# Retention states by two prefix scans per head pair instead of fifteen dependent steps

### Which function is being tuned?

```python
qkv = x @ W_qkv                                   # x is layer-normed; 16 heads of 64
q, k, v = split_heads(...)
pow_ = gamma[:, None, None] ** where(mask, diff, 0)   # decay per head, causal
ret = einsum('bhtd,bhsd->bhts', q, k) * decay
inner = einsum('bhts,bhsd->bhtd', ret, v)
cross = einsum('bhtd,hde->bhte', q, past_kv) * float(nh * hd)
r = inner + cross                                 # then a group norm over heads and time
```

### What does the change do?

Each product K^T V is written with a step of eight elements, so that in a PSUM tile the eight chunks of one state element lie side by side (chunk innermost). A scan, state = data0 * state + data1, then runs over all 512 elements of a tile in one instruction. `gpow`, its data0, holds gamma^128 everywhere except at every eighth place, where a 0 starts a new row. Slot 0 of the second tile carries the last state of the first scan, copied there by VectorE. GpSimd writes `gpow` for the next pair once the scans of the pair are done. ScalarE's casts of `Mf` read with unit step and write with a step of 128 elements. In the waits, `rec` counts 2 for each pair where it counted 15.

```diff
-            Mf = sb(p2, "Mf", [128, 15 * 64], F32)
+            Mf = [sb(p2, f"Mf{i}", [128, 512], F32) for i in range(2)]
...
+            gpow = sb(p2, "gpow", [128, 512], F32)
... GpSimd, in ret(q)
-                    yield
+                    if blk == 2 and q + 1 < 2 * NP:
+                        powers(q + 1)
+                    yield
+            def powers(q):
+                g.wait_ge(s["rec"], q * 2)
+                g.tensor_scalar(out=gpow.ap().rearrange("p (j c) -> p j c", c=8)[:, :, 1:8],
+                                in0=gpow.ap().rearrange("p (j c) -> p j c", c=8)[:, :, 1:8],
+                                scalar1=0.0, scalar2=g128[:, q % NP:q % NP + 1], op0=OP.mult,
+                                op1=OP.add).then_inc(s["gpw"], 1)
... TensorE, in ret(q)
-                        te.wait_ge(s["rec"], q * 15)
+                        te.wait_ge(s["rec"], q * 2)
...
-                            mm = te.matmul(UP[u][hh * 64:hh * 64 + 64, (c % 8) * 64:(c % 8 + 1) * 64],
+                            mm = te.matmul(UP[u].ap().rearrange("p (j c) -> p j c", c=8)[
+                                               hh * 64:hh * 64 + 64, :, c - 7 * u],
... VectorE, in ret(q)
-                for c in range(15):
-                    if c % 8 == 0:
-                        v.wait_ge(s["um"], q * 2 + c // 8 + 1)
-                    u_ = UP[c // 8][:, (c % 8) * 64:(c % 8 + 1) * 64]
-                    if c == 0:
-                        v.tensor_copy(out=Mf[:, 0:64], in_=u_).then_inc(s["rec"], 1)
-                    else:
-                        v.wait_ge(s["rec"], q * 15 + c)
-                        v.scalar_tensor_tensor(out=Mf[:, c * 64:(c + 1) * 64], in0=Mf[:, (c - 1) * 64:c * 64],
-                                               scalar=g128[:, p:p + 1], in1=u_, op0=OP.mult,
-                                               op1=OP.add).then_inc(s["rec"], 1)
+                v.wait_ge(s["gpw"], q + 1)
+                for u in range(2):
+                    v.wait_ge(s["um"], q * 2 + u + 1)
+                    if u:
+                        v.wait_ge(s["rec"], q * 2 + 1)
+                        v.tensor_copy(out=UP[1].ap().rearrange("p (j c) -> p j c", c=8)[:, :, 0],
+                                      in_=Mf[0].ap().rearrange("p (j c) -> p j c", c=8)[:, :, 7]).then_inc(s["rcc"], 1)
+                        v.wait_ge(s["rcc"], q + 1)
+                    v.tensor_tensor_scan(out=Mf[u][:, :], data0=gpow[:, :], data1=UP[u][:, :], initial=0.0,
+                                         op0=OP.mult, op1=OP.add).then_inc(s["rec"], 1)
... ScalarE, in ret(q)
-                    sc.wait_ge(s["rec"], q * 15 + c1)
+                    sc.wait_ge(s["rec"], q * 2 + half + 1)
                     for hh in range(2):
-                        sc.copy(out=Mb.ap().rearrange("p (c j) -> p c j", c=15)[
-                                    hh * 64:hh * 64 + 64, c0:c1, hh * 64:hh * 64 + 64],
-                                in_=Mf.ap().rearrange("p (c j) -> p c j", c=15)[
-                                    hh * 64:hh * 64 + 64, c0:c1, :]).then_inc(s["mb"], 1)
+                        sc.copy(out=Mb.ap().rearrange("p (c j) -> p j c", c=15)[
+                                    hh * 64:hh * 64 + 64, hh * 64:hh * 64 + 64, c0:c1],
+                                in_=Mf[half].ap().rearrange("p (j c) -> p j c", c=8)[
+                                    hh * 64:hh * 64 + 64, :, half:8]).then_inc(s["mb"], 1)
```

More of the change, by code:

```diff
@@ L703, in gpsimd_program @@
             g.memset(Mb[:, :], 0.0).then_inc(s["mbz"], 1)
+            g.memset(gpow[:, :], 0.0).then_inc(s["gm0"], 1)
+            g.wait_ge(s["const"], 16 * NCONST)
+            g.wait_ge(s["gm0"], 1)
+            powers(0)
             run({"ln1": [ln1(b) for b in range(NB)], "qkv": [qkv(q) for q in range(2 * NP)],
@@ L908, in att @@
                 if A == 0:
-                    te.wait_ge(s["rec"], 240)
+                    te.wait_ge(s["rec"], 32)
                     te.wait_ge(s["sm"], 128)
```

### What does the profiler show before the change?

One profiled execution on the slowest core, in us unless ns is written; L12 is line 12 of the kernel. 1 busy time (PEld: TensorE's weight loads), 2 busy tenths in 40 slices (PEclk: granted clock), 3 DMA queues, 4 the chain that ended last, 5 costly groups with the idle time before them and its releaser, 6 DMA issues.

```text
span 1831.3 us, 51722 instructions; the slowest of 8 cores (1822.3 to 1831.3 us)
## 1 busy us (share of the span) xinstructions
PE 1717.4 (94%) x18365; PEld 1081.3 (59%) x18365; DVE 1006.9 (55%) x2147; ACT 1013.8 (55%) x1819; POOL 877.0 (48%) x1108
## 2 busy tenths in 40 slices
PE   4899989998899999999999999999999999999886
PEld 2566655666566566566656655665656665566454
DVE  5665634567787544564654644676643343333276
ACT  3555445676551257666746655543455556576673
POOL 1122213776656986667666645433344444444210
PEclk9999999999999999999999999999999999999999
DMA  9476973898773636535523423453432222100146
GB/s 226 97 125 122 130 130 65 170 211 182 161 138 74 136 75 122 115 78 104 102 69 75 77 33 54 110 128 98 126 62 36 36 42 35 33 13 2 30 143 208
DMA packets 227164, 181.93 MB, mean 99 GB/s; under 512 B 160866, under 2 KB 201956, under 8 KB 226916
## 3 DMA queue, kind: packets, MB, share of 16 engines
q1 hardware_dynamic: 187396, 133.67, 30.1%
q0 software_dynamic: 39520, 44.96, 16.8%
HBM read 152.24 MB, written 41.94 MB: 106 GB/s over the span
## 4 chain that ended last, share of the span: by engine, by line
PE 73%; DVE 12%; issue 6%; ACT 3%; DMA 3%; POOL 3%; SPq 1%; DVEq 1%; ACTq 0%; POOLq 0%
PE PJ L878 43%; PE U L936 6%; PE PJ L753 6%; PE PJ L762 4%; PE S L923 4%; DVE Mf L1065 3%; PE RB L923 3%; DVE sd L1031 2%; PE PJ L954 2%; PE PJ L966 2%; DMA wB<-Wqkv 1%; DVE prod L1212 1%; ACT P L1526 1%; DMA rd<-rst 1%; DVE st L996 1%
## 5 line engine op out<-in xcount | busy, mean ns | idle before, releaser
L878 PE MATMUL PJ<-wF,xn 128*128 128x512 bf16 (+3 forms) x6144 | 910.4, 300 | 19.9 <-DVE prod L1212 17.8
L878 PEld LDWEIGHTS PJ<-wF,xn 128*128 128x128 bf16 x6144 | 515.0, 98 | 353.0 <-issue 106.9
L1212 DVE TENSOR_TENSOR prod<-PJ,gatesf 128x512 bf16<-128x512 f32 (+3 forms) x768 | 349.3, 487 | 546.8 <-PE PJ L878 540.4
L1526 ACT ACTIVATE P<-S,bias 128x512 bf16<-128x512 f32 x512 | 324.4, 685 | 441.4 <-PE S L923 424.3
L645 POOL TENSOR_TENSOR acc<-prod 128x256 f32<-128x256 bf16 x192 | 129.5, 675 | 451.8 <-DVE prod L1212 449.6
L753 PE MATMUL PJ<-xn,wB 128*128 128x512 bf16 x1024 | 246.3, 390 | 9.3 <-DMA wB<-Wqkv 5.5
L936 PEld LDWEIGHTS U<-va,P 128*128 128x128 bf16 x4096 | 155.7, 98 | 39.4 <-issue 10.4
L1526 ACT ACTIVATE P<-PJ,bias 128x512 bf16<-128x512 f32 x256 | 178.9, 699 | 0.0
L1526 ACT ACTIVATE P<-RB,bias 128x512 bf16<-128x512 f32 x256 | 176.7, 690 | 0.0
L936 PE MATMUL U<-va,P 128*128 128x65 bf16 x4096 | 168.6, 194 | 0.0
L753 PEld LDWEIGHTS PJ<-xn,wB 128*128 128x128 bf16 x1024 | 95.2, 100 | 120.5 <-issue 21.0
(11 more groups left out here) (117 smaller groups left out, 2067.7 us busy)
## 6 DMA issues: line engine op xcount, KB each, us to landing
xs<-x SPq DMA_DIRECT2D x51, 512.0 KB, 4.8
wF<-Wkv POOLq DMA_DIRECT2D x16, 1280.0 KB, 12.0
x1d<-xs SPq DMA_DIRECT2D x32, 512.0 KB, 5.0
x1s<-x1d SPq DMA_DIRECT2D x32, 512.0 KB, 4.8
y<-x1s SPq DMA_DIRECT2D x32, 512.0 KB, 3.1
wB<-Wqkv POOLq DMA_DIRECT2D x48, 256.0 KB, 7.9
wF<-Wq POOLq DMA_DIRECT2D x8, 1280.0 KB, 13.1
rd<-rst SPq DMA_DIRECT2D x64, 128.0 KB, 3.2
```

What stands on the lines that cost most here:

```text
L878: mm = te.matmul(ps[:, o:o + c1 - c0], xn[b][:, a * T + t * 128:a * T + (t + 1) * 128], wF[kind][:, a * 640 + c0:a * 640 + c1], start=(a = ...
L1212: v.tensor_tensor(out=prod[gc % 3][:, i % 2 * 640 + c0:i % 2 * 640 + c1].rearrange("p (e j) -> p e j", j=64), in0=ps[:, o:o + c1 - c0].rea ...
L1526: sc.activation(out=P[f % 4][hh][:, :], in_=SR[(2 * k + hh) % 4][:, :], func=AF.Exp, bias=bias[:, b0 + hh:b0 + hh + 1], scale=0.125).then_ ...
```

### How fast was the old version?

| | before |
|---|---|
| median of 3 runs | 1866.52 us (1832.65 to 2036.73) |
| the profiled execution | 1832.81 us, span of the slowest core 1831.3 us |
| spans of the 8 cores | 1822.3 to 1831.3 us |
| TensorE (matmul) busy | 1717.4 us, 94% of the span |
| VectorE busy | 1006.9 us, 55% |
| ScalarE busy | 1013.8 us, 55% |
| GpSimd busy | 877.0 us, 48% |

### What was expected?

TensorE was taken to bound the retention stage: 463.04 of 505 us busy, at most 42 us idle to regain. Shorter waits and blanks took 17 us off the profiled 1832.8 us, giving 1816 us, 8 in 10 between 1794 and 1846.

### What happened to the run time?

Slower: a run takes 4.2% more time than it did.

| | before | after |
|---|---|---|
| median | 1850.38 us of 4 runs (1832.65 to 2036.73) | 1911.37 us of 4 runs (1909.98 to 1914.11) |
| ratio | 1 | 1.0425, 95% interval 1.0408 to 1.0442 |
| span of the profiled core | 1831.3 us | 1909.9 us |
| TensorE busy | 1717.4 us | 1753.3 us |
| VectorE busy | 1006.9 us | 980.4 us |

The change is slower by 4.25%. VectorE gave up 26.5 us of work and ScalarE took on 109.9 us. Some executions were disturbed, with a lower clock on the cores of one die; the medians include them, the ratios do not.

A forecast was written before the change was run, and what follows sets the result against it.

The forecast's parts named there:

- the price of the casts: ScalarE's four casts of the states per pair, 0.62 us each before; the 17 us gain includes no added cost for them.
- doubled casts: Strongest way to slower: stepped writes double a pair's four casts, TensorE waits, 16 x 2.5 = 40 us lost, about 1872 us.
- a loss of over 2%: Whole kernel slower by over 2%: chance 0.08, against 0.74 for within 2% and 0.18 for faster by over 2%.
- the clock: TensorE in the retention stage: without gaps it keeps its clock, 0.98 there; no size given.
- The scans' price: VectorE, per pair: two scans of 512 elements and a 64-element copy take 1.5 us, or 2.8 us at half rate.
- the 43 to 64 us: VectorE time saved over 16 pairs, 2.7 to 4.0 us of each 5.5; little of it TensorE's.
- The gain: Whole kernel: 17 us off the profiled 1832.8 us, from shorter TensorE waits and blanks in the retention stage.
- the one for masked scores: TensorE's 14.5 us of waits before scores, for masked scores that follow the recurrence; not all of them follow one.
- the one for the casts: TensorE's wait for the casts of the states, 5.3 us once, charged to the recurrence chain.
- the casts behind the whole recurrence: Per pair, casts of the states (1.25 us) come only after VectorE's copy and 14 dependent steps, 0.23 and 5.27 us.
- The added GpSimd instruction: One GpSimd instruction per pair, waiting for the previous scans; it has room, with 222 of 505 us busy.

### Why was the prediction wrong?

**Main cause.** ScalarE's casts of the states, which now write bf16 with a step of 256 B, take 2.33 us instead of 0.59, and TensorE's first outputs of each pair need two of them. In the kernel before, with its recurrence untouched, turning round the order of the casts alone (element by element, chunk innermost) made the kernel 4.21% slower; the full change made it 4.25% slower. With everything of the change kept but the step moved into the read, where it is 32 B, the casts took 1.06 us and the kernel 1838.05 us instead of 1911.37.

**The step that failed** is the price of the casts. The prediction's sum counted nothing for them and gave no reason; doubled casts, 40 us lost and 1872 us in all, were its strongest way to slower, and a loss of over 2% had a chance of 0.08. They became four times as long. The number of elements is the same, but the row of the casts before, 0.62 us, writes runs of 64 elements with unit step and says nothing of a stepped write. The Trainium skill, page "Advanced Engine Details and Errata", section "SBUF Cachelines", says that SBUF has lines of 16 bytes and that an access which goes to another line each time pays a penalty. The traces agree: writes with steps of 28 to 32 B, 256 B and 272 B gave casts of 2.24, 2.33 and 2.31 us, unit step 0.59 us. The prediction had not used that rule.

**What a late cast costs** was undersized as well. The doubled casts were charged 2.5 us a pair, all four of them together. In the trace TensorE's wait is for the two casts ahead of the first outputs, 2 x (2.47 - 0.62) = 3.7 us, as in the 3.71 us of one pair's wait; in all it waited 55.3 us for them, in 15 of 16 pairs. Behind that one wait TensorE ran for 5.2 us at a granted clock of 0.50. Of the 78.1 us that the retention stage grew, 41.9 were idle and 36.2 were busy time: 5.2 of these were products K^T V that got dearer, the other 31.0 go with a mean clock of 0.92 instead of 0.98. The prediction saw the clock only as something to be gained.

**The scans' price** was bounded rightly: 1.5 to 2.8 us for two scans and a copy, against 2 x 1.22 + 0.28 = 2.7 us, near the end at half rate. The Trainium skill, page "DVE: opcode table, instruction layouts, handler registers and perf-mode slots", section "Datapath and trigger behaviour", has the built-in scan at half throughput; the trace agrees, 1.22 us for 512 elements against 0.68 us for the masked scores of 512 elements. VectorE's busy time fell by 26.5 us, though, and not by the 43 to 64 us of the prediction: the 5.5 us a pair that it took off were the elapsed time of 15 instructions, which were busy for 14 x 0.279 + 0.224 = 4.1 us.

**The gain** was 17 us in the sum and about half of that by measurement. With the scans kept and casts of the old cost (they read other elements than a state's own) the kernel took 1824.15 us, 0.41% under the kernel before, some 7.5 us. On TensorE's waits the prediction was near: the one for masked scores fell from 14.5 to 2.4 us, the one for the casts from 5.3 to 2.2 us, 15.2 us together. But the sum left out that the products, written to PSUM with a step of 32 B, got dearer: 30 of them took 0.66 us in one pair before and 1.03 us in one pair after, and their busy time rose from 11.4 to 17.6 us in the kernel with old casts. 15.2 less 6.2 is 9.0 us, near what was measured; this is a sum from one execution of each kernel, and the products were not tried alone.

The prediction also put the casts behind the whole recurrence. In the trace before, the first two of one pair start at 104.03 us, 1.4 us before the last step ends. They stand on ScalarE behind the eviction of a query block and start 0.48 us after it starts, with 15 steps (103.55 and 104.03 us in one pair) and with two scans (103.31 and 103.79 us) alike. Through the casts the recurrence held up TensorE in one pair only, the one of the 5.3 us, so little was to be gained there.

**The added GpSimd instruction**, which writes the scans' multipliers for the next pair, had room, as was said: it took 0.64 us a pair. GpSimd waited 28.8 us for the scans, and the trace puts no wait of TensorE in this stage down to GpSimd. Its share was not tried by itself.

### What carries over to other kernels?

When a change turns a layout round, price the engine that now meets the step, not only the one that is relieved: the same 512 elements cost ScalarE 0.6 us with unit step, 1.1 us with a read step of 32 B and 2.4 to 2.5 us with a write step of 32 to 272 B. If a step of this size can't be avoided, put it in the read; longer read steps beside a write with unit step were not measured. An idle stretch of TensorE can be charged again in the work behind it: here 3.6 us of idle were followed by 5.2 us at half the clock. So count a new wait that comes in every round at about one and a half times its length or more. In the changed kernel 41.9 us of idle came with 31.0 us of slower work, and with the casts alone turned round in the kernel before, 48.3 with 22.9.

### What did the runs show of the hardware?

- ScalarE's cast to bf16 was hardly sensitive to the size of the write step between 28 and 272 B: 2.24 us at 28 and 32 B, 2.33 us at 256 B, 2.31 us at 272 B, against 0.59 us with unit step. No step between these was tried. Run length did not matter much either: the 2.24 us are with runs of 64, the 2.33 us with runs of 7 and 8. With the write stepped, a read step of 256 B in place of unit step added nothing: 2.33 us both ways.
- TensorE's products of 64 columns, written to PSUM in float32 with a step of 32 B, took 1.03 us for 30 instead of 0.66 us. The Trainium skill, page "Advanced Engine Details and Errata", section "PSUM Cachelines", says that PSUM patterns that are not contiguous slow matmuls; the traces agree in the direction.
